# A one-core kernel of two transformer layers: one opening stage for loads, norm and weights, and fp16 products for the shared-key queries

## The chip, the core and the metric

The kernel runs on one NeuronCore of one Trainium2 chip. The metric is the device time of one execution in microseconds (us), the median of several runs; lower is better. The engines are TensorE (PE, with its weight loads shown as PEld), VectorE (DVE), ScalarE (ACT), GpSimd (POOL), and SyncE (SP), which issues all transfers of this kernel on one queue.

## The reference

A sequence of T = 2048 tokens of C = 128 features goes through four residual blocks:

```python
x = x + L0_attn(layernorm(x))   # causal, 16 heads of 64, q and k RMS-normed, rotary
x = x + L0_ffn(layernorm(x))    # two layers of windowed attention (8 heads) and gated MLP
x = x + L1_attn(layernorm(x))   # 16 query heads, one shared key and value head
x = x + L1_ffn(layernorm(x))    # 8 experts, the best two per token
```

The change touches the start of the first block and the whole of the third. In the third block:

```python
q = (x @ Wq + bq).reshape(B, S, H, DK)
k = x @ Wk + bk
v = x @ Wv + bv
scores = jnp.einsum('bshd,btd->bhst', q, k) / np.sqrt(DK)
out = jnp.einsum('bhst,btd->bshd', softmax(scores), v).reshape(B, S, H * DV)
return out @ Wo + bo
```

All inputs and the output are float32.

## The kernel before

`build` calls one stage after another. Each stage is a block of five instruction streams written out by hand, one for each engine, with semaphores between them; at its end all engines meet at a barrier, and nothing of the next stage starts before it. The order of work on an engine is the order in which the stream is written.

**Opening.** `load_stage` issues one transfer for x (1 MB) while GpSimd builds the constants (identities, masks). `layernorm_stage` ("ln0") normalizes x: VectorE takes statistics of 16 tiles of 128 rows, GpSimd raises variances to the power −0.5 in four groups, VectorE subtracts and scales, TensorE turns the tiles (with the identity as the moving or stationary operand), ScalarE writes the turned rows as fp16 (`xn_h`), and VectorE the rest that fp16 lost (`xn_l`). Beside that SyncE issues everything else that the first block needs, and the stage ends only when it has landed: `wqkv`, `wo` twice (into alternate halves of `wo2`), the rotary tables `tabs` and two norm weights. `causal_weights_stage` ("cw") then turns `wqkv` (24 tiles) and `wo2` (16 tiles) on TensorE, splits `wqkv` into fp16 halves `WT_h` and `WT_l`, and VectorE multiplies the tables by the norm weights (`cosw`, `sinw`, lines 751).

**Causal attention** (`causal_attention_stage`, "at0"). A software pipeline over heads, in half quarters ("slots"): while head h is computed, the projections, rotation and halves of heads h+1 and h+2 are made. The loops start at h = −2, so that head 0 runs through those steps alone. For it: TensorE projects (lines 334 to 336), ScalarE writes `raw` and V, VectorE multiplies by the cosines (548) and sums squares, GpSimd multiplies by the sines (619) and takes the inverse roots (625), VectorE adds (564), scales (571) and makes the low fp16 halves (578). GpSimd's stream begins with seven fillings (line 658): unit, and the constant rows of `q_hm` and `k_lm`, six of 2048 fp16 columns. The scores, the split of the row maxima (518) and ScalarE's copy of them wait until all seven are done (`cleared`).

**Windowed layers** (`local_stage`, "loc"). Here SyncE also loads ahead what the third block needs (`loads1`), first of all `wq` twice, into alternate halves of [128, 16, 2, 64].

**Weights of the shared attention** (`shared_weights_stage`, "kv"). VectorE adds the block's result to x, takes statistics and normalizes; TensorE turns the rows; ScalarE writes them in fp32 (`xnT`), and the keys; GpSimd takes the roots and, at the end, adds bo to x (line 1723).

**Shared attention** (`shared_attention_stage`, "at1"). 64 units: 8 row groups of 256 rows times 8 pairs of heads. A unit computes 16 tiles of keys: scores in fp16 (1424, 1425), exponentials, values in fp32 (1434). In between TensorE makes the maxima of the next unit (1406), the output of the last one (1451), its denominators (1444), and the queries of the unit after next: `queries(u)`, line 1392, two fp32 products of `wq` (128x128, a head pair member twice) with 256 columns of `xnT`:

```python
for a in range(2):
    mm = nc.tensor.matmul(ps[:, XB, HEAD[a]], wq[:, 2 * pair + a].rearrange("p a e -> p (a e)"),
                          xnT[:, g * HQ * P:(g + 1) * HQ * P], start=True, stop=True)
```

## Time and profile before

| | |
|---|---|
| median of 3 runs | 3061.74 us (3059.7 to 3063.81) |
| profiled execution, its own time | 3059.7 us |
| its span, first to last instruction | 3057.8 us |
| mean granted TensorE clock | 0.975 |
| busy: PE / DVE / ACT / POOL | 2784.5 / 2404.2 / 1765.1 / 2052.8 us |
| share of the span | 91% / 79% / 58% / 67% |

The span is divided by stages with quite different limits, so the shares are means. A row of the timeline gives start, duration, engine, line, operation, destination and sources, how many instructions were merged, and in brackets how long the engine had been idle and what ended that. Matmuls are pipelined, so rows of TensorE overlap: the distance between starts says how long one takes of the engine.

### The profile page before, as it was taken

Reading aid. Unit: us, or ns where it says so; the run is one execution under the profiler, and the core shown is the slowest. Engines: PE = TensorE matmul, PEld = TensorE weight load, DVE = VectorE, ACT = ScalarE, POOL = GpSimd, SP = SyncE. Lnnn points to the kernel's source line nnn. Section 1 sums busy time; section 2 is a strip of 40 time slices with the busy share of each in tenths; the row PEclk is TensorE's granted clock in tenths of the full one; section 3 lists DMA queues with packets and bytes.
Section 4 is the critical chain, followed back from the end, with each engine's and each line's share of the span. In section 5 each row is a group of like instructions: output and inputs, shape, how many; then the busy total and the mean of one; then the engine's idle time right before and its main releaser. Section 6 shows DMA issues by size and latency. Waiting matters only on the chain. (4 is left out here: it accounts for less than half of the span.)

```text
span 3057.8 us, 55024 instructions
## 1 busy us (share of the span) xinstructions
PE 2784.5 (91%) x20032; PEld 1458.3 (48%) x20032; DVE 2404.2 (79%) x2994; ACT 1765.1 (58%) x3685; POOL 2052.8 (67%) x1559
## 2 busy tenths in 40 slices
PE   3899999999999788788769999999999999999899
PEld 2445545554554345545534444444444444444576
DVE  4777677767777489489468988888888888888677
ACT  3666666666666478378335555555555555555587
POOL 3799899989998677267246666666666666666432
PEclk8999999999999999999879999999999999999899
DMA  4000000000000021011000000000000000000100
GB/s 91 1 1 1 1 1 1 1 1 1 1 1 1 21 55 32 23 35 32 18 1 1 1 1 1 1 1 1 1 1 1 1 1 1 1 1 1 29 29 16
DMA packets 44801, 31.49 MB, mean 10 GB/s; under 512 B 24638, under 2 KB 37488, under 8 KB 44528
## 3 DMA queue, kind: packets, MB, share of 16 engines
q1 hardware_dynamic: 44528, 27.91, 3.9%
q8 instruction: 164, 2.69, 0.4%
q14 instruction: 109, 0.89, 0.1%
HBM read 17.41 MB, written 1.05 MB: 6 GB/s over the span
## 5 line engine op out<-in xcount | busy, mean ns | idle before, releaser
L1639 POOL TENSOR_TENSOR at_acc_pool<-at_acc_pool,at_pT 128x512 f32<-128x512 f32 x576 | 741.8, 1288 | 401.3 <-ACT at_pT L1508 373.0
L1508 ACT ACTIVATE at_pT<-ps 128x512 f32<-128x512 f32 x1024 | 555.9, 595 | 395.8 <-PE ps L1425 386.6
L639 POOL TENSOR_TENSOR at_acc<-at_acc,at_pT 128x512 f32<-128x512 f32 (+3 forms) x512 | 615.0, 1201 | 104.0 <-ACT at_pT L405 36.7
L1540 DVE TENSOR_REDUCE at_negm<-ps 128x1 f32<-128x2048 f32 x256 | 586.0, 2289 | 22.7 <-PE ps L1406 8.9
L1434 PE MATMUL ps<-at_pT,V 128*64 128x256 f32 x4096 | 498.5, 385 | 0.7 <-ACT at_pT L1508 0.7
L405 ACT ACTIVATE at_pT<-ps 128x512 f32<-128x512 f32 (+3 forms) x640 | 307.0, 532 | 194.4 <-PE ps L247 117.9
L509 DVE TENSOR_REDUCE at_negm<-ps 128x1 f32<-128x128 f32 (+15 forms) x256 | 324.8, 1285 | 112.4 <-PE ps L278 109.6
L1424 PE MATMUL ps<-at_q_hh,k_hl 128*128 128x512 f16 x1024 | 393.6, 384 | 0.9 <-ACT at_pT L1508 0.9
L1425 PE MATMUL ps<-at_q_ml,k_uh 128*128 128x512 f16 x1024 | 388.9, 380 | 0.0
L1434 PEld LDWEIGHTS ps<-at_pT,V 128*64 128x64 f32 x4096 | 271.3, 136 | 220.2 <-issue 108.1
L261 PE MATMUL ps<-at_pT,at_V 128*64 128x512 f32 (+3 forms) x1280 | 282.2, 544 | 0.6 <-ACT at_pT L405 0.6
L1572 DVE TENSOR_TENSOR at_acc_dve<-at_acc_dve,at_pT 128x512 f32<-128x512 f32 x192 | 232.3, 1210 | 9.6 <-ACT at_pT L1508 2.7
L242 PE MATMUL ps<-at_q_hl,at_k_hh 128*128 128x512 f16 (+3 forms) x640 | 225.2, 352 | 1.3 <-ACT at_q_hm L457 0.8
L243 PE MATMUL ps<-at_q_hm,at_k_lm 128*128 128x512 f16 (+3 forms) x640 | 220.2, 349 | 0.0
L1424 PEld LDWEIGHTS ps<-at_q_hh,k_hl 128*128 128x128 f16 x1024 | 98.7, 96 | 232.2 <-issue 100.9
L276 PE MATMUL ps<-at_k_hh,at_q_hl 128*128 128x512 f16 (+3 forms) x640 | 156.0, 350 | 27.4 <-DVE at_negm L509 24.8
L1406 PE MATMUL ps<-k_hl,at_q_hh 64*128 64x512 f16 x512 | 156.3, 386 | 8.9 <-DVE at_negm L1540 7.2
L1406 PE MATMUL ps<-k_uh,at_q_hh 64*128 64x512 f16 x512 | 156.4, 386 | 0.0
L528 DVE TENSOR_REDUCE at_den<-ps 128x4 f32<-128x512 f32 x64 | 44.1, 689 | 130.9 <-PE ps L309 130.6
L261 PEld LDWEIGHTS ps<-at_pT,at_V 128*64 128x64 f32 x1280 | 88.3, 136 | 114.3 <-issue 100.6
L1965 DVE TENSOR_TENSOR moe_hl<-moe_hf,moe_hh 128x512 f16<-128x512 f32 x128 | 100.3, 814 | 40.1 <-ACT moe_hh L1939 39.9
L1425 PEld LDWEIGHTS ps<-at_q_ml,k_uh 128*128 128x128 f16 x1024 | 100.4, 98 | 62.2 <-issue 0.3
(260 smaller groups left out, 5640.6 us busy)
## 6 DMA issues: line engine op xcount, KB each, us to landing
loc_vs<-loc_v SPq DMA_DIRECT2D x64, 128.0 KB, 2.3
moe_w<-L_ffn_w SPq DMA_DIRECT2D x16, 256.0 KB, 2.9
loc_wqkv<-L_ffn_wqkv SPq DMA_DIRECT2D x3, 768.0 KB
wo<-L_attn_wo SPq DMA_DIRECT2D x2, 512.0 KB
wq<-L_attn_Wq SPq DMA_DIRECT2D x2, 512.0 KB, 9.1
out<-x SPq DMA_DIRECT2D x4, 256.0 KB, 2.5
loc_h<-xf SPq DMA_DIRECT2D x8, 127.0 KB
loc_wo<-L_ffn_wo SPq DMA_DIRECT2D x3, 256.0 KB
```

The source lines that it names most:

```text
L261: mm = nc.tensor.matmul(ps[a * HD:(a + 1) * HD, OB, cols], V[h % 3][:, kt, :], pT[s % RING][:, cols], start=(kt < 2), stop=(r == g and i > ...
L405: nc.scalar.activation(pT[s % RING][:, first * P:], ps[:, ST + s % 2, first * P:], ACT.Exp).then_inc(probs_ready, 1)
L509: nc.vector.tensor_reduce(negm[:, j:j + 1], banks[:, 0:(j + 1) * P], AX_X, ALU.max, negate=True).then_inc(m_taken, 1)
L639: pool.tensor_tensor(mine[:, cols], first[:, cols], pT[(s + kt) % RING][:, cols], ALU.add).then_inc(added, 1)
L1406: mm = nc.tensor.matmul(ps[:, MX + c, :], q_hh[u % 4][half, cols], k[half, keys], start=True, stop=True)
L1424: nc.tensor.matmul(out, k_hl[:, k], q_hh[u % 4][:], start=True, stop=False)
L1425: nc.tensor.matmul(out, k_uh[:, k], q_ml[u % 4][:], start=False, stop=True).then_inc(st_ready, 1)
L1434: mm = nc.tensor.matmul(ps[a * HD:(a + 1) * HD, OB, HEAD[0]], V[:, kt, :], pT[kt % RING][:, HEAD[a]], start=(kt == 0), stop=(kt == NT - 1))
L1508: nc.scalar.activation(pT[kt % RING][:], ps[:, ST + kt % 2, :], ACT.Exp).then_inc(probs_ready, 1)
L1540: nc.vector.tensor_reduce(negm[u % 2][:, m:m + 1], ps[:, MX:MX + 4, :].rearrange("p b n -> p (b n)"), AX_X, ALU.max, negate=True).then_inc ...
L1572: nc.vector.tensor_tensor(mine[:], first[:], pT[b][:], ALU.add).then_inc(added["dve"], 1)
L1639: pool.tensor_tensor(mine[:], first[:], pT[b][:], ALU.add).then_inc(added["pool"], 1)
```

## The change

1. `load_stage`, "ln0" and "cw" become one `opening_stage` ("open"). SyncE issues all transfers at its start: x in four groups of four tiles, `wqkv`, `tabs`, the two norm weights, `wo` twice. The engines work through one list of jobs in which x's groups and the weights alternate, each waiting for its own transfer. GpSimd makes only the fp32 identity ahead of the roots, and the other constants behind them.
2. In "at0" GpSimd's seven fillings move from the front of its stream to behind the inverse roots of head 0, and wait there until head 0's first low halves are made.
3. "loc" loads `wq` once, [128, 16, 64], as the last of `loads1`.
4. "kv" writes the turned rows also as fp16 halves (`xn_h`, `xn_l`: four more copies on ScalarE, four subtractions on VectorE), and GpSimd splits `wq` into `wq_h` and `wq_l` in four parts (eight operations). It no longer adds bo.
5. "at1": the queries are three fp16 products a head instead of one fp32 product, and GpSimd adds bo to all of x at the start of this stage.

```diff
-                    load_stage(nc, ps, "load0", const, x, ins["L0_attn_x"], [])
-                    layernorm_stage(nc, ps, x, xn, xn_h, ident, "ln0", low=xn_l, loads=[
...
-                    causal_weights_stage(nc, ps, "cw", const, wqkv, wo2, tabs, normw, WT_h, WT_l, WoD, cosw, sinw)
+                    opening_stage(nc, ps, "open", const, x, ins["L0_attn_x"],
...
+    JOBS = [("x", g) for g in range(2)] + [("qkv", 0), ("qkv", 1), ("x", 2), ("qkv", 2), ("x", 3)] + \
+        [("qkv", n) for n in range(3, NW)] + [("o", n) for n in range(HEADS // QG)]
...
+        @block.sync
+        def _(sp):
+            for g in range(GROUPS):
+                rows = x_in[0, g * QG * P:(g + 1) * QG * P, :]
+                sp.dma_start(x[:, QG * g:QG * g + QG, :], rows.rearrange("(t p) c -> p t c", p=P)).then_inc(x_loaded[g], 16)
+            sp.dma_start(wqkv[:], loads["wqkv"]).then_inc(qkv_loaded, 16)
+            sp.dma_start(tabs[:], loads["tabs"]).then_inc(tabs_loaded, 16)
+            for a, name in enumerate(("q_norm", "k_norm")):
+                sp.dma_start(normw[:, a, :], loads[name]).then_inc(tabs_loaded, 16)
+            for a in range(2):
+                sp.dma_start(wo2[:, :, a, :], loads["wo"]).then_inc(o_loaded, 16)
...
+                if n >= 8:
+                    pe.wait_ge(high_out, n - 7)
+                    pe.wait_ge(low_out, min(n - 7, len(SPLIT)))
...
+            statistics(0)
+            statistics(1)
+            for g in range(2):
+                normed(g)
+                statistics(g + 2)
+            low(0)
+            normed(2)
+            low(1)
+            normed(3)
+            for n in SPLIT[2:]:
+                low(n)
+            for a in range(2):
+                tables(a)
```

```diff
+            def fillings():
...
+                pool.wait_ge(lo_ready, 1)
...
             for h in range(-2, HEADS + 1):
                 for slot in range(2 * NQ):
                     half_quarter(h, slot)
+                    if (h, slot) == (-1, 0):
+                        fillings()
```

```diff
+            PART = HEADS // 4
+            shape = [C, PART, 2, HD]
+            for n in range(HEADS // PART):
+                heads = slice(n * PART, (n + 1) * PART)
+                twice = wq[:, heads].unsqueeze(2).to_broadcast(shape)
+                pool.tensor_tensor(wq_h[:, heads], twice, const["ones"][:].unsqueeze(1).unsqueeze(1).to_broadcast(shape), ALU.mult).then_inc(wq_hi, 1)
+                pool.wait_ge(wq_hi, n + 1)
+                pool.tensor_tensor(wq_l[:, heads], twice, wq_h[:, heads], ALU.subtract).then_inc(wq_low, 1)
...
+                    nc.tensor.matmul(bank, w_h, xn_h[:, rows], start=True, stop=False)
+                    nc.tensor.matmul(bank, w_h, xn_l[:, rows], start=False, stop=False)
+                    mm = nc.tensor.matmul(bank, w_l, xn_h[:, rows], start=False, stop=True)
...
+            pool.tensor_tensor(x[:], x[:], bo[:].unsqueeze(1).to_broadcast([P, NT, C]), ALU.add).then_inc(bo_added, 1)
```

Where the order of instructions moves, on GpSimd at the start of the causal attention (the line numbers of the two kernels differ; L611 opens the stage's stream, `at_sinp` are the sines' products and `at_rinv` the inverse roots of head 0, then those of head 1):

```order
 L611 UNCONDITIONAL_BRANCH
-L658 MEMSET at_unit 128x1
-L658 MEMSET at_q_hm 64x2048
-L658 MEMSET at_k_lm 64x2048
-L658 MEMSET at_k_lm 2x2048
-L658 MEMSET at_q_hm 64x2048
-L658 MEMSET at_k_lm 64x2048
-L658 MEMSET at_k_lm 2x2048
 L619 TENSOR_TENSOR at_sinp<-at_raw,sinw 128x16x32 x4
 L625 TENSOR_TENSOR at_rinv<-at_rms,minus_half 128x32
```

In the changed kernel the seven memsets (its line 660) stand behind these two rows and ahead of head 1's sines.

On VectorE the opening of the kernel before reads, up to the first row of the causal attention's stream:

```order
L86 BN_STATS ln_stats<-x 128x6 x16
L89 BN_AGGR ln_mv<-ln_stats 128x2 x16
L94 TENSOR_SCALAR xn<-x,ln_mv,ln_rstd 128x128 x16
L100 TENSOR_TENSOR xn_l<-ps,xn_h 128x512 x4
L751 SCALAR_TENSOR_TENSOR cosw<-tabs,normw 128x1024
L751 SCALAR_TENSOR_TENSOR sinw<-tabs,normw 128x16x32 x2
L758 TENSOR_TENSOR WT_l<-ps,WT_h 128x512 x6
```

and the second half of that in the changed kernel, from its last normalization on:

```order
L769 TENSOR_SCALAR open_xn<-x,open_mv,open_rstd 128x128 x4
L774 TENSOR_TENSOR WT_l<-ps,WT_h 128x512 x2
L774 TENSOR_TENSOR xn_l<-ps,xn_h 128x512
L774 TENSOR_TENSOR WT_l<-ps,WT_h 128x512
L774 TENSOR_TENSOR xn_l<-ps,xn_h 128x512
L774 TENSOR_TENSOR WT_l<-ps,WT_h 128x512 x3
L782 SCALAR_TENSOR_TENSOR cosw<-tabs,normw 128x1024
L782 SCALAR_TENSOR_TENSOR sinw<-tabs,normw 128x16x32 x2
```

The tables now stand last (both pairs), behind the low halves of x and of the weights.

On TensorE, at the queries inside a unit of the shared attention, before:

```order
L1406 MATMUL ps<-k_hl,at_q_hh 128x512
L1406 MATMUL ps<-k_uh,at_q_hh 128x512
L1392 MATMUL ps<-xnT,wq 128x256 x2
L1424 MATMUL ps<-at_q_hh,k_hl 128x512
L1425 MATMUL ps<-at_q_ml,k_uh 128x512
```

and in the changed kernel:

```order
L1475 MATMUL ps<-k_hl,at_q_hh 128x512
L1475 MATMUL ps<-k_uh,at_q_hh 128x512
L1460 MATMUL ps<-xn_h,wq_h 128x256
L1461 MATMUL ps<-xn_l,wq_h 128x256
L1462 MATMUL ps<-xn_h,wq_l 128x256
L1460 MATMUL ps<-xn_h,wq_h 128x256
L1461 MATMUL ps<-xn_l,wq_h 128x256
L1462 MATMUL ps<-xn_h,wq_l 128x256
L1493 MATMUL ps<-at_q_hh,k_hl 128x512
```

Nothing else of the unit's order moved: the maxima stand ahead, the scores behind, as before.

## Rows read from the trace of the kernel before

**Rows 1.** Windows: stretch, busy us (instructions) per engine, granted clock, DMA share, GB/s.

```profile
1600.00:1800.00 200.00, 200.00 (x1290) 88.69 (x1285) 176.67 (x162) 103.50 (x201) 129.30 (x102) 1.00 0.00 1
```

**Rows 2.** Timeline of TensorE in one unit: without queries, then around them.

```profile
2004.93 0.38 PE L1406 MATMUL ps<-k_uh,at_q_hh 64*128 64x512 f16 x1
...
2005.24 0.39 PE L1424 MATMUL ps<-at_q_hh,k_hl 128*128 128x512 f16 x1
...
2014.60 0.38 PE L1406 MATMUL ps<-k_uh,at_q_hh 64*128 64x512 f16 x1
2014.90 1.13 PE L1392 MATMUL ps<-xnT,wq 128*128 128x256 f32 x4
2015.87 0.38 PE L1424 MATMUL ps<-at_q_hh,k_hl 128*128 128x512 f16 x1
```

**Rows 3.** Timeline of TensorE in the experts' stage: fp16 products with new weights each.

```profile
2950.61 0.38 PE L1869 MATMUL ps<-moe_x_h,moe_w_l 128*128 128x512 f16 x1
2950.82 0.22 PE L1888 MATMUL ps<-moe_w_h,moe_hh 128*128 128x128 f16 x1
2950.88 0.22 PE L1889 MATMUL ps<-moe_w_l,moe_hh 128*128 128x128 f16 x1
```

**Rows 4.** Timeline of SyncE's queue: issue start and duration.

```profile
0.81 0.93 SPq L678 DMA_DIRECT2D x<-L_attn_x  x1
...
8.94 7.34 SPq L60 DMA_DIRECT2D wo<-L_attn_wo  x2
16.74 1.88 SPq L60 DMA_DIRECT2D tabs<-rope_tab  x1
18.66 4.72 SPq L60 DMA_DIRECT2D normw<-L_attn_q_norm_w  x1
```

**Rows 5.** Waits of SyncE: total us, times, longest.

```profile
SPq L667 <- DMA x<-L_attn_x: 5.5, 1, 5.5
```

**Rows 6.** Windows of the opening (columns as in rows 1).

```profile
9.60:16.40 6.80, 1.81 (x7) 1.41 (x8) 5.57 (x36) 0.60 (x1) 4.27 (x8) 1.00 1.02 262
16.40:24.00 7.60, 2.65 (x10) 1.45 (x9) 4.18 (x11) 1.79 (x3) 0.76 (x1) 1.00 1.25 219
...
8.10:21.00 12.90, 4.46 (x16) 2.86 (x16) 11.20 (x52) 3.67 (x5) 5.13 (x9) 1.00 1.01 216
28.10:36.60 8.50, 7.09 (x40) 6.89 (x40) 8.36 (x12) 5.54 (x10) 0.20 (x1) 1.00 0.00 0
```

**Rows 7.** Timeline of the causal attention's first head, TensorE, VectorE and GpSimd.

```profile
37.57 0.24 PE L334 MATMUL ps<-WT_h,xn_h 128*128 128x192 f16 x1 [2.30 <-PEq L51]
...
42.14 1.23 DVE L548 TENSOR_TENSOR at_rot<-at_raw,cosw 128x1024 f32<-128x1024 f32 x1 [5.61 <-ACT at_raw L416]
...
45.35 3.65 POOL L658 MEMSET at_k_lm<- 64x2048 f16 x2
49.09 5.87 POOL L619 TENSOR_TENSOR at_sinp<-at_raw,sinw 128x512 f32<-128x512 f32 x4
54.92 5.41 POOL L625 TENSOR_TENSOR at_rinv<-at_rms,minus_half 128x32 f32<-128x32 f32 x1
...
60.37 2.36 DVE L571 TENSOR_TENSOR at_rot<-at_rot,at_rinv 128x1024 f32<-128x1024 f32 x2 [4.13 <-POOL at_rinv L625]
...
76.63 0.17 DVE L518 TENSOR_TENSOR at_m<-at_negm,at_unit 128x4 f16<-128x4 f32 x1
```

**Rows 8.** Instructions of line 722: ns min/median/max, first and last start.

```profile
L722 PE MATMUL ps<-ident,wqkv x24: 418/421/446, 28.2 to 33.1; 128*128 128x128 f32 x24
...
L722 PE MATMUL ps<-ident,wo x16: 272/273/313, 33.3 to 35.0; 128*128 128x128 f32 x16
```

**Rows 9.** Timeline of GpSimd and VectorE in the weights stage of the shared attention.

```profile
1539.20 3.72 POOL L1723 TENSOR_TENSOR x<-x,bo 128x512 f32<-128x512 f32 x3
...
1539.27 3.99 DVE L1682 TENSOR_SCALAR kv_xn<-x,kv_mv,kv_rstd 128x128 f32<-128x128 f32 x4 [0.41 <-POOL kv_rstd L1720]
...
1549.88 0.69 DVE L1691 TENSOR_TENSOR V<-ps,bv 128x512 f32<-128x512 f32 x1
```

More of the change, by code:

```diff
@@ L652, in half_quarter @@
                     inverse_roots(h + 2)
[L654 to L659 removed]
+            def fillings():
+                parts = [(unit[:], 1 / M_UNIT)]
+                for n in range(2):
+                    parts += [(q_hm[n][HD:P, :], 0.0), (k_lm[n][HD:P, :], 0.0), (k_lm[n][HD:HD + 2, :], M_UNIT)]
+                pool.wait_ge(lo_ready, 1)
+                for n, (place, value) in enumerate(parts):
+                    pool.memset(place, value).then_inc(cleared, 1)
+                    pool.wait_ge(cleared, n + 1)
             for h in range(-2, HEADS + 1):
@@ new lines, in _ @@
+            for n, (what, f) in enumerate(JOBS):
+                if what == "x":
+                    pe.wait_ge(xn_done, QG * f + QG)
+                elif what == "qkv":
+                    pe.wait_ge(qkv_loaded, QKV_IN)
+                else:
+                    pe.wait_ge(o_loaded, O_IN)
+                if n >= 8:
+                    pe.wait_ge(high_out, n - 7)
+                    pe.wait_ge(low_out, min(n - 7, len(SPLIT)))
+                for m in range(QG):
+                    if what == "x":
+                        src = xn[:, QG * f + m, :]
+                    elif what == "qkv":
+                        src = wqkv[:, QG * f + m, :]
+                    else:
+                        src = wo2[:, QG * f + m].rearrange("p a e -> p (a e)")
@@ L1702, in _ @@
             values(0)
+            low_rows(GROUPS - 1)
             low(2)
@@ L1730, in turn @@
                 wait(pe, xnT_out, g - 1)
+                wait(pe, xn_low, g - 1)
                 for i in range(QG):
```

195 lines of the change are left out of this document (107 added, 88 removed).

## Prediction

> **What bounds the kernel now.** I first read the busy shares by stage. In the shared attention TensorE never idles: 200.00 us busy of 200 with the granted clock at 1.00, VectorE at 88%, GpSimd at 65%, ScalarE at 52% [rows 1]. What TensorE saves there is saved. Then I read TensorE's order in one of the 64 units. Each unit has one place where the queries of the unit after next are made: two fp32 products, recorded as four instructions. Without queries, the last maximum's matmul and the next scores start 0.31 us apart (2004.93 to 2005.24); with them 1.27 us (2014.60 to 2015.87) [rows 2]. The queries cost 0.96 us of each unit.
>
> The opening is another regime: no engine is full, and stages wait for each other. The SyncE queue shows one transfer of x, then, after a barrier, everything else [rows 4, 5]. The windows give VectorE 11.20 us of work in the layernorm stage and 8.36 us in the weights stage, and the rates of the transfers [rows 6]. The first projection of the causal attention starts at 37.57 us; the raw q and k of head 0 are out at 42.14; but GpSimd clears buffers until 49.0, so its sines start at 49.09, its inverse roots at 54.92, and VectorE cannot scale q and k before 60.37, when it goes on at once with the rest of head 0 [rows 7]. TensorE has next to nothing to do meanwhile. So what ends last there is the chain raw, sines, roots, scale.
>
> **The opening stage.** Its VectorE work is the same in another order: 11.20 + 8.36 = 19.6 us. All of x landed at 0.81 + 0.93 + 5.5 = 7.24 [rows 4, 5]; it is 1.05 MB, and at the 262 GB/s of [rows 6] three quarters take 3.0 us, so the first quarter should be there near 4.5. With an allowance of 0.5 for the first wait on GpSimd's root VectorE ends near 24.6. The other candidate is the last transfer, wo. Behind x lie wqkv (1.57 MB), the tables (1.05) and wo (1.05): at 262, 219 and 262 GB/s [rows 6] 6.0 + 4.8 + 4.0 us after x's data, which end near 6.5: 21.3, landed by about 22. The queue may hold wo back: the issue of the norm weights took 4.72 us and ended at 23.4, just before the tables' data did, as if it waited for them, and the two wo issues took 7.34 [rows 4]. In a row behind x they make 0.81 + 0.93 + 0.9 (wqkv, taken as x) + 1.88 + 4.72 + 7.34 = 16.6, which the data outlast; if the norm weights wait for the tables' data (6.5 + 6.0 + 4.8 = 17.3), wo is issued until 24.6 and lands by 25.5. I take 22.5. Then come 16 transposes of wo: 24 of wqkv started from 28.2 to 33.1 (0.21 us each), the 16 of wo from 33.3 to 35.0 (0.11) [rows 8], so 1.8 to 3.4 us, taken as 2.7, and an eviction, 0.7 as VectorE's of the same size [rows 9]: 25.9. The seam to the next stage was 37.57 less about 36.6, with which the window of the weights stage closes, 1.0 [rows 6, 7]; so the first projection starts at 27.0. Floor: VectorE, 25.6; ceiling: 30.
>
> **The clock there.** The transposes of wqkv have a median of 421 ns, those of wo 273 [rows 8]: the same instruction at 1.2 and at 2.4 GHz, at half speed after idle time and at full speed after a stretch of work, although the granted clock reads 1.00 in this stretch [rows 6], before any change of it was recorded. In the new opening TensorE works in bits and waits for wo, so the projections may begin at half speed. They took 42.14 − 37.57 = 4.57 us [rows 7]; at half speed the 48 matmuls of 192 columns alone need 48 × 0.16 = 7.7, up to 3.1 us more. I take a little under half, 1.4: raw out at 33.0. The Trainium skill (TensorE: Matmul & The Clock Gate, What's actually happening) says that the slow state is the default and that activity releases it; by it alone raw would be out at 34.7. The transposes' durations agree with it, the clock column does not.
>
> **Fillings behind head 0's chain.** The seven memsets leave the front. The sines start with raw (33.0), take 5.87, the root 5.41: 44.3. Beside the memsets VectorE's cosines took their usual 1.23 [rows 7]; beside GpSimd's adds in the weights stage of layer 1 VectorE's four normalizations took 3.99, about as long as the 3.72 of the three adds [rows 9]. The sines will now run with the cosines, so I add one such block, 1.2: 45.5 instead of 60.37, **−14.9**. The Trainium skill (SBUF — State Buffer, Who interferes with whom) speaks against the move: a VectorE instruction with two SBUF inputs and a GpSimd one that reads SBUF exclude each other, while one that only writes does not. By it the cosines pay where the memsets cost them nothing; without it the sum would be −16.1. What waits for the fillings: they follow head 0's first low halves, which came 2.36 (scaling) + 1.2 after 60.37, so near 49.1; 11.4 us later (37.6 to 49.0) they end near 60.5. VectorE's first use of them was at 76.63, now near 61.7 [rows 7]. That covers them by 1.2 us; if the cover goes, as much is lost. Bounds of this part: 25.6 + 4.6 + 5.9 + 5.4 = 41.5 (−19) and 30 + 7.5 + 7.4 + 6.4 = 51.3 (−9). The rest of the causal attention moves up as a block.
>
> **Layer 1's loads.** One wq transfer less and at the end of its row: the queue is free some us earlier, but the attention there is held by VectorE's tables and GpSimd's masks, so 0.
>
> **The weights split in the stage ahead.** GpSimd loses four adds and gains eight products of the same 128x512. Three of the adds took 3.72 us, 1.24 each [rows 9]. Eight at 1.24 to 1.8 (half as much again, beside VectorE), begun near 1539.9, one subtraction later than the adds, end between 1549.8 and 1554.3. VectorE gets four subtractions and ScalarE four copies of 128x512, each near the 0.69 of VectorE's last addition, 2.8 us an engine; I take half of it to lie in waits. The stage ended with VectorE at 1549.88 + 0.69 = 1550.57 [rows 9]. I take **+1.8**, bounds 0 and +6. The addition of bo to all of x moves to the next stage's start, where GpSimd waits for the first probabilities; x is first used a unit later. I allow +0.3 for a collision.
>
> **The queries.** Six fp16 products of 256 columns replace four passes. 512 fp16 columns go by in 0.21 us (2950.61 to 2950.82), so 256 take 0.107, as 256 columns at 2.4 GHz should. Is a new weight matrix for each hidden? The nearest rows: fp16 matmuls of 128 columns with new weights start 0.06 us apart [rows 3], so loading doesn't show even at half the length. 6 × 0.107 + 0.1 (0.31 less one spacing of 0.21) = 0.74 against 0.96: 0.22 to 0.23 a unit, times the 62 units whose queries lie in the loop: **−14.0**. The first unit's queries stand on the path, and start after a pause: at half clock four passes take 4 × 0.43 and six products 6 × 0.21: −0.4. Bounds: −20 if the seam vanishes too, and +23 if each of the six shows a load of 0.10, nearly twice the 0.06 in which a load and 128 columns pass together; I stay at the hidden end, where the 128-column rows stand.
>
> **Sum:** −14.9 + 0 + 1.8 + 0.3 − 14.0 − 0.4 = −27.2. The profiled execution took 3059.7 us (span 3057.8), 2 below the median of the three runs, so 3032.5 by it and 3034.5 by the median; I say **3033**. Its own bounds: parts at their plausible ends, 3023 to 3044.
>
> **Rivals.**
> - *The saving in the units is taken by someone else.* VectorE is idle for 23 us of 200 [rows 1], but TensorE's 100% counts overlapping ends, and small waits for ScalarE could hide in it. For it: scores wait for exponentials. Against: without queries 0.31 us from a maximum to the next scores is enough for ScalarE [rows 2], and the place with queries keeps 1.05. Then only the opening counts: 3061.7 − 13.2 = 3048.5. Chance 0.09.
> - *The opening gives back most of its gain.* wo waits behind the norm weights and lands by 25 or later, the projections run at half clock, sines and cosines block each other: the ceiling above, −9 instead of −14.9, or worse. 3039 to 3043; chance 0.12.
> - *Slower: weight loads exposed.* TensorE has no idle time, so six loads a unit that don't hide behind 256 columns lengthen each unit. From 0.073 us exposed per matmul the loop costs more than the rest of the change gives: 0.44 a unit over 62 units takes back the 14.0 and the other 13.2. At 0.10 each the loop is at +23 instead of −14, 37 more than the sum: 3070. Against: [rows 3]. Chance 0.02.
> - *It doesn't do what it says:* the fillings, now waiting for head 0's halves, still run into the second head's sines or the first use. Then up to 6 of the 14.9 return: 3039. Chance 0.04.
>
> **How the numbers follow.** Forecast 0.73, rivals 0.27. The range holds the forecast's bounds and the weaker openings, not the first rival's: 3023 to 3045. A measurement here tells 0.2% (6 us) from no change. All cases but the exposed loads end faster by more than that, and I leave 0.02 for a mixture near zero: 0.96, 0.02, 0.02.
>
> **What would show it.** In the new profile: the first projection near 27 and the first scaling by the roots near 45.5; memsets ending before the first split of a maximum; the spacing around the queries 1.05 instead of 1.27 us, and a unit shorter by 0.22; TensorE still at 200 of 200; the weights stage of layer 1 at most 6 us longer. A unit of the old length, or a scaling after 52, would make the prediction wrong.

## The result and the profile after

The kernel before took 3062.77 us (median of 4, 3059.7 to 3065.42) on this chip, the changed one **3030.47 us** (median of 4, 3026.42 to 3033.02): a ratio of 0.9889, with a 95% interval of 0.9877 to 0.9901, so 30 to 38 us less. The profiled executions took 3059.7 and 3026.42 us, 33.3 apart. Where those lie is read from where each stage's first instruction stands in the two traces (us):

| stretch, from and to | before | after | difference |
|---|---|---|---|
| opening and causal attention, to the local stage's first statistics | 1061.67 | 1048.97 | −12.70 |
| local stage, to the first statistics of the shared attention's weights stage | 466.21 | 464.04 | −2.17 |
| weights stage, to the first query | 25.75 | 26.86 | +1.11 |
| shared attention, to the issue of the experts' first load | 1297.38 | 1277.85 | −19.53 |
| experts, to the issue of the output | 189.86 | 189.89 | +0.03 |

The first part of the changed kernel's page, busy time by engine:

```profile
PE 2768.0 (92%) x20160; PEld 1449.0 (48%) x20160; DVE 2408.8 (80%) x2998; ACT 1767.3 (58%) x3689; POOL 2062.0 (68%) x1563
```

The sums moved by little (TensorE's by 16.5 us, VectorE's and GpSimd's rose); the opening's part of the gain was waiting, and shows only in the stretches.

**The units.** A window in the shared attention, columns as in [rows 1]:

```profile
1586.00:1786.00 200.00, 200.00 (x1329) 88.27 (x1328) 179.20 (x163) 105.49 (x204) 131.47 (x103) 1.00 0.00 1
```

TensorE is still full, 200 of 200 us. VectorE went from 176.67 [rows 1] to 179.20, as it does the same work in less time. The timeline of TensorE around one unit's queries:

```profile
1993.41 0.38 PE L1475 MATMUL ps<-k_uh,at_q_hh 64*128 64x512 f16 x1
1993.72 0.28 PE L1460 MATMUL ps<-xn_h,wq_h 128*128 128x256 f16 x1
1993.84 0.27 PE L1461 MATMUL ps<-xn_l,wq_h 128*128 128x256 f16 x1
...
1994.27 0.27 PE L1462 MATMUL ps<-xn_h,wq_l 128*128 128x256 f16 x1
1994.38 0.38 PE L1493 MATMUL ps<-at_q_hh,k_hl 128*128 128x512 f16 x1
```

From the last maximum to the next scores it is 0.97 us, where it was 1.27 [rows 2]. The six products take 0.11 each (0.12 the first), and the scores start 0.11 us behind the start of the last, so without a gap. Where the queries of before spent more shows in a narrower window of that trace, with the second to fourth of their four instructions merged, and the fourth alone:

```profile
2015.22 0.81 PE L1392 MATMUL ps<-xnT,wq 128*128 128x256 f32 x3
2015.65 0.38 PE L1392 MATMUL ps<-xnT,wq 128*128 128x256 f32 x1
```

The first of the four starts at 2014.90 and the scores at 2015.87 [rows 2]. So the first took 0.32 us of the engine, and each of the others 0.215 to 0.22, the time of two of the fp16 products. The 0.1 us over lie in the first fp32 instruction, where the stream passes from fp16 to fp32; on the way back to fp16 there is none.

**The opening.** SyncE's queue in the changed kernel:

```profile
4.38 5.66 SPq L719 DMA_DIRECT2D tabs<-rope_tab  x1
10.10 5.76 SPq L721 DMA_DIRECT2D normw<-L_attn_q_norm_w  x1
15.91 0.43 SPq L721 DMA_DIRECT2D normw<-L_attn_k_norm_w  x1
16.38 4.08 SPq L723 DMA_DIRECT2D wo<-L_attn_wo  x2
```

and the windows beside it (the last column is GB/s, the one before the DMA share, and before that the granted clock):

```profile
14.00:16.00 2.00, 2.00 (x10) 2.00 (x11) 0.29 (x1) 0.66 (x2) 0.25 (x2) 1.00 1.02 195
16.00:18.00 2.00, 2.00 (x11) 2.00 (x10) 1.68 (x3) 1.49 (x3) 0.00 (x0) 1.00 0.27 60
18.00:20.00 2.00, 1.89 (x15) 1.65 (x13) 1.68 (x4) 1.74 (x4) 0.00 (x0) 1.00 0.44 99
20.00:22.00 2.00, 0.00 (x0) 0.00 (x0) 2.00 (x4) 0.63 (x2) 0.00 (x0) 1.00 1.09 227
22.00:24.00 2.00, 0.00 (x0) 0.00 (x0) 2.00 (x4) 0.00 (x0) 0.00 (x0) 0.50 1.08 209
```

The issue of the first norm weight, 32 KB, held the queue for 5.76 us, although the second took 0.43; wo was issued only from 16.38 us on. The data rate has a hole there, 60 and 99 GB/s. TensorE ran out of work near 20 us, and its granted clock reads 0.50 from 22 us on (1.2 of 2.4 GHz). The timelines of TensorE, VectorE and GpSimd from there to head 0's first maxima:

```profile
25.07 3.67 PE L745 MATMUL ps<-ident,wo 128*128 128x128 f32 x16 [5.18 <-DMA wo<-L_attn_wo]
30.42 0.24 PE L334 MATMUL ps<-WT_h,xn_h 128*128 128x192 f16 x1 [1.67 <-PEq L51]
...
34.99 1.23 DVE L548 TENSOR_TENSOR at_rot<-at_raw,cosw 128x1024 f32<-128x1024 f32 x1 [8.71 <-ACT at_raw L416]
35.05 5.93 POOL L619 TENSOR_TENSOR at_sinp<-at_raw,sinw 128x512 f32<-128x512 f32 x4 [20.80 <-ACT at_raw L416]
40.92 1.21 DVE L548 TENSOR_TENSOR at_rot<-at_raw,cosw 128x1024 f32<-128x1024 f32 x1
41.09 6.33 POOL L625 TENSOR_TENSOR at_rinv<-at_rms,minus_half 128x32 f32<-128x32 f32 x1
42.06 2.39 DVE L564 TENSOR_TENSOR at_rot<-at_rot,at_sinp 128x1024 f32<-128x1024 f32 x2
47.45 2.36 DVE L571 TENSOR_TENSOR at_rot<-at_rot,at_rinv 128x1024 f32<-128x1024 f32 x2 [3.00 <-POOL at_rinv L625]
...
58.67 3.65 POOL L660 MEMSET at_k_lm<- 64x2048 f16 x2
64.07 0.17 DVE L518 TENSOR_TENSOR at_m<-at_negm,at_unit 128x4 f16<-128x4 f32 x1
```

Beside [rows 7]: the first projection moved from 37.57 to 30.42, raw from 42.14 to 34.99, the scaling from 60.37 to 47.45. The fillings end at 62.32, 1.75 us ahead of their first use.

**The weights stage**, GpSimd and VectorE; [rows 9] are their counterparts, in a stage that began 14.87 us later:

```profile
1524.93 1.04 POOL L1809 TENSOR_TENSOR wq_h<-wq,ones 128x512 f16<-128x512 f32 x1
1525.10 4.41 DVE L1755 TENSOR_SCALAR kv_xn<-x,kv_mv,kv_rstd 128x128 f32<-128x128 f32 x4
...
1533.52 1.15 POOL L1811 TENSOR_TENSOR wq_l<-wq,wq_h 128x512 f16<-128x512 f32 x1
1536.08 0.69 DVE L1769 TENSOR_TENSOR V<-ps,bv 128x512 f32<-128x512 f32 x1
```

The eight splits run from 1524.93 to 1534.67 and end before VectorE does (1536.77). VectorE is what the stage waits for, 1.1 us later than before, counted from the stage's own start.

### The profile page after: what moved, and what is told of

Same layout as the page of the kernel before. It is cut to its first block and busy times, and to the rows that moved or that the text cites. A ratio compares the mean times of both kernels' runs of the same rounds, so it can differ in the third digit from the quotient of the medians.

```text
span 3024.5 us, 55243 instructions
## 1 busy us (share of the span) xinstructions
PE 2768.0 (92%) x20160; PEld 1449.0 (48%) x20160; DVE 2408.8 (80%) x2998; ACT 1767.3 (58%) x3689; POOL 2062.0 (68%) x1563
## 5 line engine op out<-in xcount | busy, mean ns | idle before, releaser
L1609 DVE TENSOR_REDUCE at_negm<-ps 128x1 f32<-128x2048 f32 x256 | 586.0, 2289 | 22.5 <-PE ps L1475 8.9
L242 PEld LDWEIGHTS ps<-at_q_hl,at_k_hh 128*128 128x128 f16 x640 | 62.4, 97 | 139.5 <-issue 102.3
```

The source lines that it names most:

```text
L242: nc.tensor.matmul(out, k_hh[h % 2][:, k], q_hl[h % 2][:, cols], start=True, stop=False)
L1609: nc.vector.tensor_reduce(negm[u % 2][:, m:m + 1], ps[:, MX:MX + 4, :].rearrange("p b n -> p (b n)"), AX_X, ALU.max, negate=True).then_inc ...
```

## Experiments

Each kernel's time is a median over its own runs, beside the kernel before on the same chip at the same time; the ratio is to that. "Changed kernel" is the one whose profile stands above.

**The units: the queries alone, and a fourth product.** The first kernel is the one before with only layer 1's part of the change (3 to 5 of its list), of which the core is

```diff
-                    mm = nc.tensor.matmul(ps[:, XB, HEAD[a]], wq[:, 2 * pair + a].rearrange("p a e -> p (a e)"),
-                                          xnT[:, g * HQ * P:(g + 1) * HQ * P], start=True, stop=True)
+                    nc.tensor.matmul(bank, w_h, xn_h[:, rows], start=True, stop=False)
+                    nc.tensor.matmul(bank, w_h, xn_l[:, rows], start=False, stop=False)
+                    mm = nc.tensor.matmul(bank, w_l, xn_h[:, rows], start=False, stop=True)
```

> The kernel before with only layer 1's part of the change: three fp16 products, weights and rows split in the stage ahead, bo added at the attention's start; opening and fillings as before. Theory now: every unit with queries loses 0.30 us (1.27 to 0.97 us from the last maximum's matmul to the next scores), 62 of them 18.6, the first unit 0.6, the stage ahead gains 1.1: 18 us less than before, 3044. By the sizes of the prediction (0.22 to 0.23 a unit, 1.8 for the stage): 12.3 less, 3050. Rival, another engine takes the saving: 3061 to 3064.

Measured: 3045.8 us (3044.1 to 3047.65) against 3061.54, ratio 0.9942 (0.9925 to 0.9958), 13 to 23 us less. In its trace the shared attention takes 1276.75 us instead of 1297.38, the weights stage 26.96 instead of 25.75, the spacing around the queries is 0.97 us, and the opening is that of before (scaling at 60.31). So nobody takes the saving, and it is nearer to 20 us than to the 14.4 that the prediction gave it. The traced execution (3047.65 us) lies only 12.05 below the traced one of before (3059.7), because its local stage took 472.95 us, 6.7 more than in that trace, with nothing changed in it but the loads; to that below. The medians are 15.7 apart, and their interval holds the 19.4 that the two stages give.

The second is the changed kernel with one more product:

```diff
-                    mm = nc.tensor.matmul(bank, w_l, xn_h[:, rows], start=False, stop=True)
+                    nc.tensor.matmul(bank, w_l, xn_h[:, rows], start=False, stop=False)
+                    mm = nc.tensor.matmul(bank, w_l, xn_l[:, rows], start=False, stop=True)
```

> The changed kernel with a fourth product, low weights by low rows, in every head's queries: eight fp16 products of 256 columns stream as many columns as the two fp32 products before (four passes each). Theory: a product costs its columns and nothing else, 0.11 us, 0.22 a unit, 62 units: 13.6 more than the changed kernel, 3044, and from the last maximum to the next scores 1.19 us, still 0.09 below the 1.27 of before: that rest is the gap at the passage from fp32 to fp16 matmuls, which the prediction kept and which is gone. If every new weight matrix cost something of its own: over 3047. If TensorE weren't the limit: below 3035.

Measured: 3047.36 us (3045.05 to 3053.81), ratio 0.9946 (0.993 to 0.9963). Its timeline:

```profile
2030.38 0.38 PE L1476 MATMUL ps<-k_uh,at_q_hh 64*128 64x512 f16 x1
...
2031.46 0.27 PE L1463 MATMUL ps<-xn_l,wq_l 128*128 128x256 f16 x1
2031.57 0.38 PE L1494 MATMUL ps<-at_q_hh,k_hl 128*128 128x512 f16 x1
```

1.19 us, as expected: a product costs 0.11 us. Its shared attention takes 1291.54 us, 13.7 more than the changed kernel's and 5.84 less than before. Eight products of 0.11 take what four fp32 instructions take at 0.215 each, so 0.08 of the 1.27 us were none of that: over 62 units that is 5.0 of the 5.84. By the median alone, 3 above the 3044 that the theory gave, the case of new weights with a cost of their own (over 3047) would stand. The trace speaks against it: the products follow each other at 0.11 us, and what is too long is the local stage (473.45 us, 9.4 more than the changed kernel's), in an execution that was the slowest of the four.

**The fillings: undone, and alone.** In the changed kernel the seven memsets go back to the front of GpSimd's stream:

```diff
-                pool.wait_ge(lo_ready, 1)
...
+            fillings()
             for h in range(-2, HEADS + 1):
...
-                    if (h, slot) == (-1, 0):
-                        fillings()
```

> The changed kernel with the seven memsets back at the front of GpSimd's stream. Theory: they run from about 30.5 to 41.9 us, so head 0's sines start at 41.9 and not 35.05; VectorE's root mean squares and first rotations then lie beside the sines' start or ahead of it, so the roots take 5.4 us and not 6.33: scaling near 53.3 instead of 47.45, 6 us more than the changed kernel, 3036. If the roots' 6.33 don't come from VectorE's work beside them: 6.9 more. Rival, the move of the fillings is worth nothing beside the new opening: 3030.

Measured: 3036.74 us (3036.1 to 3037.18), ratio 0.9914 (0.9898 to 0.9931), 4 to 6 us more than the changed kernel in its two sets of runs. GpSimd and VectorE there:

```profile
37.76 3.65 POOL L659 MEMSET at_k_lm<- 64x2048 f16 x2
41.50 5.87 POOL L619 TENSOR_TENSOR at_sinp<-at_raw,sinw 128x512 f32<-128x512 f32 x4
44.01 2.26 DVE L564 TENSOR_TENSOR at_rot<-at_rot,at_sinp 128x1024 f32<-128x1024 f32 x1 [4.20 <-POOL at_sinp L619]
47.34 5.43 POOL L625 TENSOR_TENSOR at_rinv<-at_rms,minus_half 128x32 f32<-128x32 f32 x1
47.41 1.25 DVE L564 TENSOR_TENSOR at_rot<-at_rot,at_sinp 128x1024 f32<-128x1024 f32 x1 [1.15 <-POOL at_sinp L619]
52.80 2.36 DVE L571 TENSOR_TENSOR at_rot<-at_rot,at_rinv 128x1024 f32<-128x1024 f32 x2 [4.14 <-POOL at_rinv L625]
```

The roots take 5.43 us here, with one of VectorE's additions beside their first 1.3 us and VectorE at rest from then on, as before (5.41 [rows 7]); and 6.33 in the changed kernel, beside the cosines of k and both additions. VectorE's own first addition took 2.26 us beside the sines here, and as long in the trace of before; the two together take 2.39 in the changed kernel. The other kernel is the one before with only the memsets moved:

```diff
-            for n, (part, value) in enumerate(fillings):
-                pool.memset(part, value).then_inc(cleared, 1)
...
+                    if (h, slot) == (-1, 0):
+                        fillings()
```

> The kernel before with nothing changed but the place of the seven memsets. Theory: head 0's sines start with its raw values at 42.1 instead of 49.1, and collide with VectorE's sums as in the changed kernel (12.46 us from raw to scaling): scaling at 54.6 instead of 60.37, 5.8 us less than before, 3055.5. Rival by the prediction's first bound, the sines collide with the cosines fully and the fillings run into the second head: 3 us less or nothing.

Measured: 3056.81 us (3053.38 to 3061.96) against 3063.94, ratio 0.9976 (0.9967 to 0.9986); scaling at 54.48, the roots 6.33 again, raw to scaling 12.46. So the move is worth 5.4 to 5.9 us of the scaling by itself, and the two parts of the opening add up to within 0.5 us: 5.89 for the move alone and 7.57 with the memsets back in front (60.37 to 52.80), against 12.92 for both.

**The changed kernel once more,** with no edit. 

> The changed kernel once more, to see what of its trace repeats. Theory: the opening and the shared attention repeat to within 0.5 us (first projection 30.4, scaling by the roots 47.4, shared attention 1277.9 from its first query to the next stage's loads), while the local stage, 464.0 us in the changed kernel's trace and 466 to 474 in the others although its code is the same, moves with the places where TensorE's clock falls. Rival: the local stage is 464 again, and its 2.2 us are the change's own, through the loads that now come in another order.

Measured: 3032.52 us (3030.07 to 3033.59), ratio 0.9899 (0.9883 to 0.9916). First projection 29.92, scaling 46.95, the shared attention 1277.31: they repeat. The local stage took 469.85 us and not 464.04. Over the fourteen traces of this case it took from 464.0 to 473.5 us. TensorE's clock moves with it: its mean over the stage is 0.94 in the two shortest (464.04 and 466.21) and 0.91 in the longest (473.45), though 0.94 again in the 469.85 of this run. The windows of the kernel before, at the place where its local stage falls behind:

```profile
1452.00:1456.00 4.00, 1.88 (x40) 1.52 (x29) 3.50 (x5) 1.88 (x11) 2.78 (x3) 1.00 0.07 15
1456.00:1460.00 4.00, 3.16 (x16) 2.79 (x16) 1.44 (x6) 2.03 (x9) 0.00 (x0) 0.59 0.00 0
```

and of the same place in the changed kernel:

```profile
1440.00:1444.00 4.00, 1.68 (x26) 1.34 (x19) 3.52 (x6) 2.26 (x13) 2.40 (x2) 1.00 0.06 13
1444.00:1448.00 4.00, 3.17 (x50) 2.66 (x48) 1.50 (x9) 2.76 (x9) 1.23 (x1) 1.00 0.00 0
```

Each follows a stretch in which TensorE was busy for less than half of the time; in one execution the clock fell behind it, in the other it didn't. ScalarE's instructions stand 12.8 us apart ahead of this place (1457.70 and 1444.93) and 15.0 behind it (1465.73 and 1450.73). So the −2.17 of the table above go with the clock in these two executions. Whether the loads' new order has a small share of its own in this stage can't be told from single traces that differ by 9 us.

**The hole in the opening.** Seven kernels move the transfers, and one of them keeps TensorE busy too. What each trace gives (us; "wo" is the start of its transposes, "tables" the end of VectorE's tables, "to raw" the time from the first projection to VectorE's cosines, which wait for the last raw values, and "scaling" the start of VectorE's scaling by the roots). The third row is the kernel with a fourth product, whose opening is that of the changed kernel:

| kernel | wo | tables | first projection | to raw | scaling | time, ratio to before (interval) |
|---|---|---|---|---|---|---|
| changed | 25.07 | 26.29 | 30.42 | 4.57 | 47.45 | 3030.47, 0.9889 (0.9877–0.9901) |
| changed, again | 24.82 | 25.76 | 29.92 | 4.57 | 46.95 | 3032.52, 0.9899 (0.9883–0.9916) |
| fourth product, same opening | 24.37 | 25.05 | 29.72 | 6.19 | 48.36 | 3047.36, 0.9946 (0.9930–0.9963) |
| norm weights first | 26.17 | 28.99 | 30.76 | 6.05 | 49.26 | 3036.94, 0.9911 (0.9894–0.9928) |
| wo ahead | 19.41 | 29.34 | 30.45 | 6.68 | 49.58 | 3032.26, 0.9904 (0.9886–0.9922) |
| wo on a second queue | 24.03 | 29.14 | 30.26 | 7.44 | 50.15 | 3035.11, 0.9903 (0.9886–0.9919) |
| norm weights left out | 22.74 | 25.94 | 27.05 | 6.22 | 45.73 | 3029.26, 0.9891 (0.9874–0.9907) |
| norm weights late | 23.31 | 25.43 | 27.96 | 5.99 | 46.41 | 3032.02, 0.9898 (0.9881–0.9914) |
| late, wo ahead | 19.43 | 28.06 | 29.17 | 5.97 | 47.60 | 3031.57, 0.9901 (0.9885–0.9918) |
| late, TensorE busy | 22.71 | 25.41 | 26.52 | 4.58 | 43.55 | 3025.98, 0.9877 (0.9861–0.9894) |

With the local stage's scatter of 9 us the times alone tell few of these apart; the columns of the traces do, each for one execution. How far one execution goes shows in the third row: with the opening unchanged, wo's transposes ran at half clock as in the changed kernel, but the clock had not come back when the projections began, and they took 6.19 us instead of 4.57:

```profile
24.37 3.67 PE L745 MATMUL ps<-ident,wo 128*128 128x128 f32 x16 [6.10 <-DMA wo<-L_attn_wo]
29.72 0.32 PE L334 MATMUL ps<-WT_h,xn_h 128*128 128x192 f16 x1 [1.67 <-PEq L51]
```

and a window in the projections, whose third number from the end is the granted clock:

```profile
30.00:32.00 2.00, 2.00 (x15) 1.84 (x13) 0.00 (x0) 0.72 (x3) 0.00 (x0) 0.50 0.31 81
```

So a difference of 1.6 us in the column "to raw" can come without any change of the opening.

*Norm weights from ScalarE's queue, first of all:*

```diff
-            for a, name in enumerate(("q_norm", "k_norm")):
-                sp.dma_start(normw[:, a, :], loads[name]).then_inc(tabs_loaded, 16)
...
+            for a, name in enumerate(("q_norm", "k_norm")):
+                act.dma_start(normw[:, a, :], loads[name]).then_inc(tabs_loaded, 16)
             for n in range(len(JOBS)):
```

> The changed kernel with the two small norm weights issued from ScalarE's queue instead of SyncE's. Theory: in the changed kernel wo's issue began only at 16.4 us because the norm weights' issue ahead of it on the queue stood still from 10.1 to 15.9 while the tables were on their way, and the DMA rate fell to 60 and 99 GB/s meanwhile; without that wo lands near 21.5 instead of 25.1, VectorE's tables (to 26.3) bound the stage, the first projection starts at 27.4 instead of 30.4: 3 us less than the changed kernel, 3027.5. Rival, the transfers are limited by their rate in any order: no change, 3030. Rival, ScalarE's issue holds up its copies of x's halves: 3031 to 3035.

The theory and both rivals fell. VectorE's first and second wait for x there:

```profile
6.19 0.87 DVE L760 BATCH_NORM_STATS2 open_stats<-x 128x6 f32<-128x128 f32 x4 [6.19 <-DMA x<-L_attn_x]
...
10.00 0.87 DVE L760 BATCH_NORM_STATS2 open_stats<-x 128x6 f32<-128x128 f32 x4 [2.65 <-DMA x<-L_attn_x]
```

x's first quarter landed 2.5 us later than in the changed kernel (3.71), VectorE's tables ended 2.7 later and wo came 1.1 later; the rate from 2 to 4 us is 121 GB/s instead of 274. At the start the 64 KB hold up what they run beside.

*wo ahead of the tables on SyncE's queue:*

```diff
+            for a in range(2):
+                sp.dma_start(wo2[:, :, a, :], loads["wo"]).then_inc(o_loaded, 16)
             sp.dma_start(tabs[:], loads["tabs"]).then_inc(tabs_loaded, 16)
...
-            for a in range(2):
-                sp.dma_start(wo2[:, :, a, :], loads["wo"]).then_inc(o_loaded, 16)
```

> The changed kernel with wo issued ahead of the tables and norm weights, the order that the kernel before had and in which its DMA rate showed no hole. Theory: nothing waits behind the norm weights any more: wo lands by 17 us, the tables by 21 and the norm weights by 22, VectorE's tables run from 22 to 27 and bound the stage; the first projection starts at 28 instead of 30.4, the scaling at 45 instead of 47.45. Rival, the norm weights' issue stands still for 5 us again and now holds up the tables' own products: VectorE ends at 30, the first projection at 31, no gain.

The rival came: wo was turned at 19.41, but VectorE waited for the norm weights until 24.57, and TensorE, idle from 21.3 on, began the projections at half clock.

```profile
24.57 1.23 DVE L782 SCALAR_TENSOR_TENSOR cosw<-tabs,normw 128x1024 f32<-128x1024 f32 x1 [3.05 <-DMA normw<-L_attn_k_norm_w]
```

*wo from ScalarE's queue, behind its first copy:*

```diff
-                sp.dma_start(wo2[:, :, a, :], loads["wo"]).then_inc(o_loaded, 16)
...
+                if n == 0:
+                    for a in range(2):
+                        act.dma_start(wo2[:, :, a, :], loads["wo"]).then_inc(o_loaded, 16)
```

> The changed kernel with wo's two transfers issued from ScalarE's queue behind its first copy, at about 9 us, SyncE's row without them. Theory: a queue issues the next transfer only when those ahead have nearly drained, each queue for itself, so wo's data fill the hole at 16 to 20 us: wo lands near 21, VectorE's tables (26.3 or a little later) bound, first projection 27.4 to 28. Rival, the two queues share the engines as in the run with the norm weights aside, where x landed 2.5 us later: wqkv and the tables land later by what wo takes, 4 us, first projection 30 to 31.

The rival again, and more: the rate had no hole until 20 us, but wo and the norm weights both landed near 24, and ScalarE's second copy waited for 4.06 us behind the issue of wo (4.60). A queue of its own did not make this transfer free.

*The norm weights left out:*

```diff
-                sp.dma_start(normw[:, a, :], loads[name]).then_inc(tabs_loaded, 16)
...
+            pool.memset(normw[:], 1.0).then_inc(tabs_loaded, 1)
```

> The changed kernel without the norm weights' two transfers: GpSimd fills their tile with ones, so the two norms' own weights are left out of the computation. It prices the hole in the DMA rate. Theory: the hole at 16 to 20 us is the norm weights' own slow transfer (64 KB at 20 to 60 GB/s, 3 us, with nothing behind it in the row), and wo's issue stands behind it: without it wo lands at 21 to 22 instead of 25.1, its transposes end by 25, VectorE's tables (26.3) bound: first projection 27.3 instead of 30.4, at TensorE's full clock as in the changed kernel: raw out 31.9, scaling 44.3. Rival: the hole is the latency of issuing wo and stays, wo at 24, projection 29.5.

The hole is gone; the same windows read

```profile
16.00:18.00 2.00, 2.00 (x12) 2.00 (x11) 1.58 (x3) 1.49 (x3) 0.00 (x0) 1.00 0.90 195
18.00:20.00 2.00, 1.42 (x14) 1.18 (x11) 1.92 (x4) 1.89 (x5) 0.00 (x0) 1.00 1.02 203
```

and the first projection starts at 27.05. So the norm weights' transfer made the hole; without it wo came 2.3 us earlier and the projection 3.4. What the projection followed here was no longer wo, whose transposes ended at 24.71, but VectorE's tables (25.94). The second half of the theory fell: the projections' clock fell after they had begun, with starts 0.08 us apart and from 28.04 on 0.16, and they took 6.22 us instead of 4.57. Of the 3.4 us won, 1.65 went back.

*The norm weights late*, from ScalarE's queue behind its first copy:

```diff
+                if n == 0:
+                    for a, name in enumerate(("q_norm", "k_norm")):
+                        act.dma_start(normw[:, a, :], loads[name]).then_inc(tabs_loaded, 16)
```

> The changed kernel with the norm weights issued from ScalarE's queue behind its first copy (about 9.3 us), neither at the start, where they delayed x, nor in SyncE's row. Theory: their slow transfer runs beside wqkv and the tables, SyncE's row has no hole, and all is as without them: wo at 21 to 22, first projection near 27.4, scaling near 44.4, 3 us less than the changed kernel. Rival: beside other transfers they slow those down as they did x (2.5 us): wo near 24, projection near 29.5, scaling 46.5.

and the same with wo ahead: 

> As the run with the norm weights issued late from ScalarE's queue, and wo ahead of the tables on SyncE's row. Theory: wo is transposed right behind wqkv by 21.3 us, the tables land near 21 and bound through VectorE: 26.3, first projection 27.3; but TensorE has nothing to do from 21.3 on, its clock falls, and the projections run at half speed as in the run with wo ahead (6.7 us from the first projection to raw instead of 4.6): raw near 33.9, scaling near 46.4, 2 us more than with wo last. Rival, the clock stays at full speed: scaling 44.3, the better order.

In the first of the two kernels the issues of the norm weights, with nothing ahead on ScalarE's queue, took 0.39 and 0.45 us. Its first projection comes at 27.96, and it pays 1.4 us of clock, so the scaling gains 1.0 and 0.5 us over the two traces of the changed kernel (2.0 over the third row), and the time nothing that can be told. The second is worse by 1.2 us in the trace, as the theory had it, but for another reason: the tables landed near 23 rather than 21. The clock costs it the same 1.4.

*The norm weights late, and TensorE kept busy* in the wait for wo:

```diff
+                if what == "o":
+                    for m in range(32 if f == 0 else 0):
+                        nc.tensor.transpose(ps[:, n % 8, 0:P], xn[:, 0, :], const["ident"][:])
+                    pe.wait_ge(o_loaded, O_IN)
```

> As the run with the norm weights issued late from ScalarE's queue, and TensorE kept busy while it waits for wo: 32 transposes of rows of x, whose output nobody reads, between the last of wqkv and the first of wo (about 19.3 to 22.8 us). Theory: what the earlier wo gains is given back where TensorE's clock falls in that wait, so that the projections run at half speed (6.0 to 6.2 us from the first projection to raw against 4.6); kept busy it doesn't fall: wo's transposes take 2.0 us, first projection near 27.0, raw near 31.6, scaling near 44.1, against 47.45 and 46.95 in the two traces of the changed kernel and 46.4 without the busy work: some 3 us less than the changed kernel, 3028. Rival: the pause between wo's last transpose and the first projection (2 us) is enough for it to fall: raw 33.2, scaling 45.7.

TensorE's timeline in this kernel, and VectorE's scaling:

```profile
18.74 3.66 PE L736 MATMUL ps<-ident,open_xn 128*128 128x128 f32 x32
22.71 1.97 PE L745 MATMUL ps<-ident,wo 128*128 128x128 f32 x16 [0.32 <-DMA wo<-L_attn_wo]
26.52 0.24 PE L334 MATMUL ps<-WT_h,xn_h 128*128 128x192 f16 x1 [1.85 <-PEq L51]
...
31.10 1.23 DVE L548 TENSOR_TENSOR at_rot<-at_raw,cosw 128x1024 f32<-128x1024 f32 x1 [5.68 <-ACT at_raw L416]
43.55 2.36 DVE L571 TENSOR_TENSOR at_rot<-at_rot,at_rinv 128x1024 f32<-128x1024 f32 x2 [3.00 <-POOL at_rinv L625]
```

The granted clock reads 1.00 up to 34 us, and here the durations agree with it: wo's transposes take 1.97 us instead of 3.67, and the projections 4.58. The scaling comes 3.9 and 3.4 us before those of the changed kernel, and the local stage begins at 1045.37 us instead of 1048.97 and 1048.99. Against the run without the busy work the scaling gains 2.9 us: 0.6 because wo happened to land earlier, 0.8 ahead of the projections and 1.4 in them. The time is 3025.98 us (3023.18 to 3027.77): seven of the changed kernel's eight runs lie above all four of this one, and none of the others came as low. The intervals of the two ratios to before overlap, though, and the two were not run side by side. That the busy work holds the clock up is shown by one trace and made likely by these four times; as the table's third row shows, the clock at the projections differs from execution to execution.

## Why the prediction was right, and by which steps it was off

The forecast was 3033 us in a range of 3023 to 3045; the median is 3030.47. Against the profiled execution of before the sum was −27.2, and the trace has −33.3; by the medians (3062.77 and 3030.47) it is −32.3. In the main the mechanisms were the right ones. That the forecast came within 3 us owes something to luck: the units saved 4.6 us more than forecast and the weights stage cost 0.7 less, the opening gave 2.0 less, and the forecast was counted from a time of before that lay 1 to 3 us under the one measured beside it. The terms:

- **Queries: −14.0 predicted, −18.6 measured, the term that was mis-sized most.** The 0.107 us a product were right (0.11), and new weights cost nothing, as the fp16 rows had said [rows 3]. The step that failed is the added "0.1 (0.31 less one spacing of 0.21)": I let a gap of the old queries stay, and it went with the fp32 products, whose first instruction had held it (0.32 us against 0.215). Measured 0.66 us for the queries where 0.74 was taken: 0.30 a unit, 62 times. The prediction's own bound for that case (−20, the seam gone) held it. The first unit gives −0.6 instead of −0.4: from its first query to its first maxima it took 2.46 us instead of 3.07. That is −19.2 of the −19.53; the last 0.3 were not traced.
- **Opening: −14.9 predicted, −12.9 at the scaling.** The step that failed is "I take 22.5" for wo's landing. The other reading that the same paragraph gave, that the norm weights' issue waits and wo lands by 25.5, was the right one (25.07). The rate was misread too: the window with 262 GB/s holds mostly wqkv [rows 6], and wo ran at 227 and 209, so its 4.0 us of data take 4.8. The ceiling of 30 for the first projection was passed as well (30.42): it put the 2.7 us of a mean beside the late landing (25.5 + 2.7 + 0.7 + 1.0 = 29.9), and wo's 16 transposes all ran at half clock, 3.67 us from the first start to the last end. With its own 3.4 the ceiling would have been 30.6. VectorE's end was early in the sum too, 24.6 where the trace has 26.29: it left out that VectorE waits for the first turned weights (1.91 us).
- **Clock: 1.4 predicted, nothing paid in this trace.** The projections took 4.57 us, as before. The slow transposes of wo ended at 28.7, and the granted clock, 0.80 over 28 to 30 us, was back at 1.00 before the projections. That is no rule of this opening: it was so in three of the four traces that have it (with the changed kernel once more and with the fillings in front), and in the fourth, the kernel with a fourth product, the projections began at half clock and took 6.19 us. In the kernels that brought wo earlier without busy work 1.4 to 2.9 us were paid. So an allowance was the right kind of term, and it came out at nothing by chance. With the norm weights left out, the projection (27.05 for 27.0), raw (33.27 for 33.0) and scaling (45.73 for 45.5) all stand where the prediction put them, but in part by luck: the projection followed VectorE's tables and not wo. The granted clock agrees with the Trainium skill (TensorE: Matmul & The Clock Gate, What's actually happening), by which the slow state is the default and activity releases it: it fell in the idle time from 20 us on and rose behind wo's transposes, and with TensorE kept busy it read 1.00 and the projections took 4.58 us. By that page alone raw was to come at 34.7; it came at 34.99, but for the wait for wo, not at half clock.
- **Sines beside VectorE: +1.2 predicted, +1.18 measured** (12.46 us from raw to scaling, against the 11.28 from the sines to the scaling in [rows 7]). The size was right by luck and the place wrong: the sines with the cosines took 5.93 instead of 5.87; it is the roots that took 0.9 more, beside three of VectorE's instructions with two SBUF inputs (40.92 to 44.45 us). With one such beside their start they took 5.41 to 5.43. The Trainium skill (SBUF — State Buffer, Who interferes with whom) says that a VectorE instruction with two SBUF inputs and a GpSimd one that reads SBUF exclude each other. The traces agree in part: the sines beside the cosines show next to nothing of it, the roots show it beside three instructions and not beside one, and in the traces with the fillings in front it was VectorE that paid, with time to spare, with 2.26 us for its first addition beside the sines and 1.25 for the second. No run moves VectorE's instructions alone, so that the roots' 0.9 us come from them stays an inference from what ran beside them.
- **Fillings: cover of 1.2 us predicted, 1.75 measured.** Undone, they cost 5.35 us of the scaling.
- **Weights stage: +1.8 predicted, +1.1 measured.** The splits took 1.04 to 1.49 us each, 1.22 on average where 1.24 to 1.8 was taken, and lie beside VectorE's chain. What the stage pays is VectorE's added subtractions, in part in its old waits. The collision with bo (+0.3) did not show: the addition took 4.50 us from 1539.78 on, and the first maxima ran beside its end in their usual 2.29.
- **Loads of layer 1: 0 predicted; −2.2 in the traces,** a scatter of the local stage by TensorE's clock, which single executions carry and medians carry less.

Of the rivals, the saving taken by another engine fell (200 of 200, and 20 us in the run with the queries alone). That of the opening came half true: wo did wait behind the norm weights, but in the traced execution the clock did not add to it, and the collision of sines and cosines was 0.06 us. The exposed weight loads fell with the 0.11 us, and the fillings clear their first use.

## What to carry to other kernels

When all transfers are issued at once, what counts is who stands in the row behind a transfer that moves little and takes long: price each by its own rate, and its issue by what is still on its way ahead of it (5.76 us behind the tables, 0.39 on an empty queue), and put it where nothing waits behind it. A wait that is removed next to an engine with a clock of its own can be given back as speed: where TensorE must wait for a load, useless transposes in the wait can be worth more than the earlier load. One trace is one execution: a second one of the same opening differed by 1.6 us in the projections. When an fp32 product is replaced by fp16 ones in a full stream, count the gap at the entry to fp32 too; it went here, and made a quarter of the saving in the units.

## What the runs showed of the hardware that was not expected

- Two norm weights of 256 bytes, each copied to 128 partitions (64 KB in all), drove the data rate to 60 and 99 GB/s over 4 us, while wo, moved in packets of 256 bytes as well, ran at 227 and 209 GB/s right behind them. Issued first, they delayed x's first quarter by 2.5 us. That all 128 rows read the same 256 bytes may be the cause; no run separates that. The packets themselves were no slower (in the trace's packet records a median of 15 ns, of wo's 18): the time lay between them.
- The passage from fp16 to fp32 products cost 0.1 us: the first of the four fp32 instructions took 0.32 us of TensorE and the others 0.215 each, as much as two fp16 products of the same columns, and the fp16 scores behind the last started without a gap. With eight fp16 products in their place the stretch was 0.08 us shorter.
- The same local stage took from 464.0 to 473.5 us over fourteen executions, and its mean granted clock from 0.91 to 0.94; in the two traces compared above the clock fell at one place in the one and not in the other.
